# One layer norm spread over the first attention steps, two projections moved forward, and another order in the step of the widest tile

### What is the reference?

```python
x = x + 0.5 * ffn(layernorm(x))
x = x + attn(layernorm(x))
x = x + 0.5 * ffn(layernorm(x))

def attn(x):
    q, k, v = (einsum('bsd,dnh->bsnh', x, w) for w in (wq, wk, wv))
    q, k = rope(q) / sqrt(128), rope(k)
    p = softmax(where(causal, einsum('bqnh,bknh->bnqk', q, k), -1e30))
    return einsum('bqnh,nhd->bqd', einsum('bnqk,bknh->bqnh', p, v), wo)
```

### Which lines change?

It has two parts.

The first is the passage from the first FFN to the attention. The statistics of the last chunk go to the end of VectorE's step 1, the normalisation to step 2, its transposes to TensorE's steps 3 and 4 (into bank 6), the high and low parts to steps 4 and 5. The normalised chunk gets a buffer of its own, where it was in a buffer of probabilities. The projection of step 0 goes into the end of the FFN, between the two halves of the last `down_a`, and that of step 2 into step 0. On VectorE the low part of the correction (`dm_low_part`) goes ahead of a low part of the rotation, and the update of x ahead of a multiplication by the cosine.

The second is the step in which the widest tile (i = 7, 1024 keys) has its scores. TensorE turns tile 5 right after these scores, ahead of the values or the output projection. ScalarE writes the high parts of tile 4 ahead of the two half swaps of the projection of step 6. VectorE writes the low parts of tile 4 ahead of the maximum of tile 7.

```diff
+LAST_NORM_AT = 2
+            xn_last = sbuf(st, "xn_last", [P, CT, D])
-        xn_last = probs[3][:].rearrange("p (a d) -> p a d", a=CT)
+        def widest_next(t):
+            return t % SEQ_TILES == SEQ_TILES - 2
# POOL, attention
+                    if first and t == LAST_NORM_AT:
+                        layer_norm(2 * CHUNKS - 1)
# ACT, attention
+                    if 0 < t < STEPS and widest_next(t - 1):
+                        before = side_work(p, t - 1, first, last)
+                        if before:
+                            swap_halves(before[2], misc_bank(t - 1))
-                    if first and t == 0:
-                        layer_norm_high(2 * CHUNKS - 1, CHUNKS - 1)
-                    if side and side[0] == "proj":
+                    if first and LAST_NORM_AT + 2 <= t < LAST_NORM_AT + 2 + KT:
+                        layer_norm_high(2 * CHUNKS - 1, CHUNKS - 1, (PV_BANK, PV_BANK), (t - LAST_NORM_AT - 2,))
+                    if side and side[0] == "proj" and not widest_next(t):
                         swap_halves(side[2], misc_bank(t))
# DVE, end of the first FFN
-                    if f == 0:
-                        rope_low_part(dve, 0, 0, 0)
                     dm_low_part(g)
                     if f == 0:
+                        rope_sum(1, 1)
+                        rope_low_part(dve, 0, 0, 0)
+                        rope_low_part(dve, 1, 0, 1)
                         rope_cos(2, 2, FIRST_PROJECTIONS[2])
-                        rope_sum(1, 1)
-                        rope_low_part(dve, 1, 0, 1)
-                        rope_cos(3, 3, FIRST_PROJECTIONS[3])
                     update_x(g, c)
             ffn(0)
+            rope_cos(3, 3, FIRST_PROJECTIONS[3])
             split_pair("v", 0)
             rope_sum(2, 2)
-            dve.wait_ge(x_updated, 2 * CHUNKS)
-            dve.nop(nofuse=True)
-            layer_norm_stats(2 * CHUNKS - 1, CHUNKS - 1)
-            layer_norm(2 * CHUNKS - 1, CHUNKS - 1, dst=xn_last)
# DVE, attention
+                    widest = t < STEPS and widest_next(t - 1)
+                    if tile and widest:
+                        turned_low(*tile)
                     if t < STEPS:
                         view, a, n = score_view(t % 2, t % SEQ_TILES)
...
-                    if first and t == 0:
-                        layer_norm_low(2 * CHUNKS - 1, CHUNKS - 1)
+                    if first and LAST_NORM_AT + 2 <= t < LAST_NORM_AT + 2 + KT:
+                        layer_norm_low(2 * CHUNKS - 1, CHUNKS - 1, (PV_BANK, PV_BANK), (t - LAST_NORM_AT - 2,))
+                    if tile and not widest:
+                        turned_low(*tile)
...
+                    if first and t == LAST_NORM_AT - 1:
+                        dve.wait_ge(x_updated, 2 * CHUNKS)
+                        dve.nop(nofuse=True)
+                        layer_norm_stats(2 * CHUNKS - 1, CHUNKS - 1)
+                    if first and t == LAST_NORM_AT:
+                        layer_norm(2 * CHUNKS - 1, CHUNKS - 1, dst=xn_last)
# PE, end of the FFN
-                for j in range(2):
-                    down_a(last, FULL, j)
+                down_a(last, FULL, 0)
+                if f == 0:
+                    pe.wait_ge(silu_done, 2 * HT * CHUNKS)
+                    pe.wait_ge(gate_weighed, 2 * HT * CHUNKS)
+                    side(0, 0, True, False)
+                down_a(last, FULL, 1)
# PE, attention (bank_free: the first use of bank 7 waits for x_updated)
+                    if t < STEPS:
+                        scores(p, t, first)
                     if first and t == 0:
-                        side(p, t, first, last)
-                        scores(p, t, first)
-                        layer_norm(2 * CHUNKS - 1, xn_last)
-                    else:
-                        if t < STEPS:
-                            scores(p, t, first)
+                        side(p, 2, first, last)
+                    elif tile and widest:
+                        turn(*tile)
+                    if not (first and t in (0, 2)):
                         side(p, t, first, last)
...
-                    if tile:
+                    if tile and not widest:
                         turn(*tile)
+                    if first and LAST_NORM_AT + 1 <= t < LAST_NORM_AT + 1 + KT:
+                        turn_last(t - LAST_NORM_AT - 1)
```

More of the change, by code:

```diff
@@ L221, in build @@
             xn_odd = sbuf(st, "xn_odd", [P, CT, D])
+            sbuf(st, "before_v1", [P, CT, D])
+            xn_last = sbuf(st, "xn_last", [P, CT, D])
         x_loaded = [sem(f"x_loaded{c}") for c in range(CHUNKS)]
@@ L616, in _ @@
                 rope_sin(k, k // 2)
-                if k == 2:
-                    layer_norm(2 * CHUNKS - 1)
             attention(0, True, False)
@@ L637, in keep_logits, with layer_norm_high @@
                 act.activation(logitsT(c), ps[0:EXPERTS, LOGIT_BANKS[c], :], ACT.Copy).then_inc(logitsT_kept, 1)
-            def layer_norm_high(n, c, banks=(OUT0, OUT1)):
-                for kt in range(KT):
+            def layer_norm_high(n, c, banks=(OUT0, OUT1), kts=range(KT)):
+                for kt in kts:
                     act.wait_ge(xn_turned, KT * n + (kt + 1))
@@ L892, in layer_norm, with layer_norm_low @@
                     ins.then_inc(xn_ready, 1)
-            def layer_norm_low(n, c, banks=(OUT0, OUT1)):
-                for kt in range(KT):
+            def layer_norm_low(n, c, banks=(OUT0, OUT1), kts=range(KT)):
+                for kt in kts:
                     dve.wait_ge(xn_high, KT * n + (kt + 1))
@@ L1196, in norm_early, with turned_low @@
                     layer_norm_low(n, c, LN_BANKS[c])
+            def turned_low(q, s):
+                i = s % SEQ_TILES
+                half = P * (i % 2)
+                for n, (slot, count) in enumerate(tile_groups(i)):
+                    dve.wait_ge(pT_high, groups_before(q, s) + n + 1)
+                    bank = T_BANK + (GROUPS_AT[i] + n) % 2
+                    low(dve, pT_l[i // 2 % 2][:, slot:slot + count, half:half + P],
+                        ps[:, bank, 0:P * count].rearrange("p (a b) -> p a b", a=count),
+                        pT_h[i // 2 % 2][:, slot:slot + count, half:half + P]).then_inc(pT_ready, 1)
             def attention(p, first, last):
@@ L1211, in attention @@
                         invert_sum(p, t, first)
+                    tile = tile_of_step(p, t, T_LAG + 1, first)
+                    widest = t < STEPS and widest_next(t - 1)
+                    if tile and widest:
+                        turned_low(*tile)
                     if t < STEPS:
@@ L1225, in attention @@
                         rope_low_part(dve, 2 + t, 0, 2 + t)
-                    if first and t == 0:
-                        layer_norm_low(2 * CHUNKS - 1, CHUNKS - 1)
-                    tile = tile_of_step(p, t, T_LAG + 1, first)
-                    if tile:
[L1230 to L1238, removed]
+                    if first and LAST_NORM_AT + 2 <= t < LAST_NORM_AT + 2 + KT:
+                        layer_norm_low(2 * CHUNKS - 1, CHUNKS - 1, (PV_BANK, PV_BANK), (t - LAST_NORM_AT - 2,))
+                    if tile and not widest:
+                        turned_low(*tile)
                     side = side_work(p, t, first, last)
@@ L1325, in bank_free @@
                 elif bank == MISC_BANKS[-1]:
-                    pe.wait_ge(xnT_ready, KT * 2 * CHUNKS)
+                    pe.wait_ge(x_updated, 2 * CHUNKS)
             def project(index, u, k, bank):
@@ L1625, in weigh @@
                 need(pe, o_ready, index)
+                if index == 0:
+                    pe.wait_ge(xnT_ready, KT * 2 * CHUNKS)
                 if first_unit:
@@ L1655, in project_out, with turn_last @@
                 bank_user[bank] = "o", index
+            def turn_last(kt):
+                pe.wait_ge(xn_ready, 2 * CHUNKS)
+                if kt > 0:
+                    pe.wait_ge(xnT_ready, KT * (2 * CHUNKS - 1) + kt)
+                for tt in range(CT):
+                    ins = pe.transpose(ps[:, PV_BANK, P * tt:P * tt + P], xn_last[:, tt, P * kt:P * kt + P], ident[:])
+                ins.then_inc(xn_turned, 1)
             def attention(p, first, last):
@@ L1661, in attention @@
                 for t in range(STEPS + (DRAIN_STEPS if last else 0)):
+                    widest = t < STEPS and widest_next(t - 1)
+                    tile = tile_of_step(p, t, T_LAG, first)
+                    if t < STEPS:
+                        scores(p, t, first)
                     if first and t == 0:
-                        side(p, t, first, last)
-                        scores(p, t, first)
-                        layer_norm(2 * CHUNKS - 1, xn_last)
-                    else:
-                        if t < STEPS:
-                            scores(p, t, first)
+                        side(p, 2, first, last)
+                    elif tile and widest:
+                        turn(*tile)
```

(6 more changed lines are left out.)

### Where does the old version spend its time?

The page is one execution under the profiler, slowest core; times in us unless marked ns, Lnnn a source line. Parts: engine busy times, 40 slices in busy tenths (PEclk is TensorE's granted clock), DMA queues, the critical chain, the costliest instruction groups (busy, mean ns, idle before and its releaser), DMA issues.

```text
span 1499.6 us, 25599 instructions
## 1 busy us (share of the span) xinstructions
PE 1420.6 (95%) x8912; PEld 1265.2 (84%) x8912; DVE 1058.1 (71%) x2368; ACT 906.9 (60%) x1881; POOL 786.6 (52%) x701
## 2 busy tenths in 40 slices
PE   5899999699999999999999999999999987899998
PEld 4688888588999899999989998999899975788886
DVE  7567776877767776777677777776776776575665
ACT  3534443577767767777677667776776653444433
POOL 4555444355555555565555555555555543655443
PEclk9899999899999999999999999999999999999999
DMA  4000001000000000000000000000000030000000
GB/s 165 1 1 1 1 1 50 22 8 16 8 8 8 15 8 8 15 8 8 15 1 8 23 1 8 22 1 8 8 1 2 1 110 1 0 15 1 15 15 15
DMA packets 11422, 23.40 MB, mean 16 GB/s; under 512 B 928, under 2 KB 5024, under 8 KB 11168
## 3 DMA queue, kind: packets, MB, share of 16 engines
q1 hardware_dynamic: 11296, 21.78, 4.4%
HBM read 19.68 MB, written 2.10 MB: 15 GB/s over the span
## 4 chain that ended last, share of the span: by engine, by line
PE 84%; DVE 11%; issue 3%; ACT 1%; POOL 1%; DMA 0%; DVEq 0%; ACTq 0%; POOLq 0%
PE ps L1278 24%; PE ps L1280 24%; PE ps L1279 24%; PE ps L1619 9%; DVE ps L1217 2%; DVE pT_l L314 1%; DVE mixed L1020 1%; DVE hid L1010 1%; PE ps L1291 1%; DVE stats L870 1%; DVE hid L997 0%; DVE spread L889 0%; POOL um_l L314 0%; DVE xn L889 0%; DVE part_sum L1036 0%
## 5 line engine op out<-in xcount | busy, mean ns | idle before, releaser
L597 POOL TENSOR_SCALAR probs<-probs,inv_sum 128x128 f32<-128x128 f32 (+7 forms) x256 | 213.2, 833 | 383.0 <-DVE inv_sum L1173 382.9
L1217 DVE CUSTOM_DVE_ANT_0 ps<-ps,causal 128x128 f32<-128x128 f32 (+7 forms) x256 | 195.0, 762 | 210.9 <-PE ps L1280 209.2
L825 ACT ACTIVATE probs<-ps,neg_max 128x128 f32<-128x128 f32 (+7 forms) x256 | 189.1, 739 | 79.3 <-DVE neg_max L1217 79.3
L314 POOL TENSOR_TENSOR hid_l<-hid,hid_h 128x512 fp32r<-128x512 f32 x80 | 107.5, 1344 | 182.8 <-ACT hid_h L680 182.8
L314 DVE TENSOR_TENSOR pT_l<-ps,pT_h 128x512 fp32r<-128x512 f32 (+3 forms) x384 | 200.7, 550 | 2.3 <-ACT pT_h L804 1.9
L804 ACT ACTIVATE pT_h<-ps 128x512 fp32r<-128x512 f32 (+3 forms) x384 | 174.3, 490 | 37.2 <-PE ps L1619 34.7
L586 POOL TENSOR_TENSOR rot_sin<-swapped,rope 128x512 f32<-128x512 f32 x128 | 165.4, 1293 | 54.7 <-ACT swapped L781 54.7
L1619 PE MATMUL ps<-ident,probs 128*128 128x128 f32 x1152 | 170.6, 275 | 21.7 <-DVE pT_l L314 19.3
L1280 PE MATMUL ps<-pT_h,v_l 128*128 128x256 f32 (+1 forms) x640 | 179.2, 280 | 0.0
L1279 PE MATMUL ps<-pT_l,v_h 128*128 128x256 f32 (+1 forms) x640 | 179.1, 280 | 0.0
L1278 PE MATMUL ps<-pT_h,v_h 128*128 128x256 f32 (+1 forms) x640 | 178.2, 278 | 0.8 <-DVE oA_l L314 0.8
(11 more groups left out here) (184 smaller groups left out, 4068.4 us busy)
## 6 DMA issues: line engine op xcount, KB each, us to landing
w_raw<-attn_w SPq DMA_DIRECT2D x32, 256.0 KB, 2.7
w_in<-ffn_w SPq DMA_DIRECT2D x12, 576.0 KB, 8.6
x_sb<-x_in SPq DMA_DIRECT2D x4, 512.0 KB, 5.5
out<-x_sb SPq DMA_DIRECT2D x3, 512.0 KB, 2.9
rope<-rope_w SPq DMA_DIRECT2D x1, 1024.0 KB, 7.9
w_in<-ffn_w SPq DMA_DIRECT2D x2, 264.0 KB, 4.9
expand_raw<-expand_w SPq DMA_DIRECT2D x2, 256.0 KB, 7.8
out<-x_sb SPq DMA_DIRECT2D x2, 256.0 KB, 2.1
```

The lines of the kernel that those rows point to most:

```text
L314: return eng.tensor_tensor(dst, src, high.bitcast(F32), ALU.subtract)
L597: pool.tensor_scalar(probs[s % 4][:, 0:n], probs[s % 4][:, 0:n], inv_sum[:, s % 4:s % 4 + 1], 1.0, ALU.mult, ALU.mult).then_inc(probs_read ...
L825: act.activation(probs[t % 4][:, 0:a * n].rearrange("p (a n) -> p a n", a=a), view, ACT.Exp, bias=neg_max[:, t % 4:t % 4 + 1], scale=-1.0, ...
L1217: dve.tensor_tensor_reduce(out=view, in0=view, in1=causal[:, SEQ - a * n:].rearrange("p (a n) -> p a n", a=a), scale=-SCALE, scalar=HUGE, ...
```

### How fast was the old version?

| what | before |
|---|---|
| median of 3 runs | 1498.7 us (1498.55 to 1500.48) |
| profiled execution | 1501.39 us, its span 1499.6 us |
| granted TensorE clock, mean | 0.985 |
| TensorE (PE) busy | 1420.6 us (95%) |
| VectorE (DVE) busy | 1058.1 us (71%) |
| ScalarE (ACT) busy | 906.9 us (60%) |
| GpSimd (POOL) busy | 786.6 us (52%) |
| TensorE in the chain that ended last | 84% of the span |

### Did it help?

Slower: a run takes 0.63% more time than it did.

The changed kernel takes 1509.84 us (median of 7 runs, 1505.71 to 1513.21) against 1500.48 us (median of 7, 1497.87 to 1503.47) for the kernel before. The ratio is 1.0063, with a 95% interval of 1.0047 to 1.0078: it is slower by some 9 us, 0.6%.

The account below looks back on a forecast made before the run. TensorE, busy for 95% of the span, was taken to bound the kernel. 1498.7 less 12 us (widest steps) and 5 us (passage) gave 1481.7, said as 1482 us, between 1474 and 1493, with 0.93 for faster.

Parts of the forecast that it names:

- That TensorE waits for low parts of tile 4 in the widest step, 0.52 us each, and that writing them ahead of the maximum ends this: Attention, transposes of tile 5: 32 waits of 0.52 us, 16.7 us in all, go when VectorE writes these low parts earlier.
- That only a quarter of it would come back, where the steps with values have their exponential later: Widest steps with values: exponential of tile 7 and parts of tile 5 some 0.9 us later; about 12 us of gain stay.
- That the later half swap would be harmless, as bank 7 is free in time: Widest step: the later half swap ends during TensorE's transposes, which last 0.85 us, so bank 7 should be free in time.
- That the passage gives 5 us: First FFN to attention: TensorE's waits of 6.32 and about 2 us go; 5 of these 8 us counted, VectorE having hardly a gap.
- The strongest way to slower: Widest tiles: ScalarE's later exponential of tile 7 delays the following step by 0.7 us, passage gains nothing: 1504 us; slower 0.04.

### Why was the prediction wrong?

The forecast was 1482 us, 17 us under before: 12 us from the widest steps and 5 us from the passage from the first FFN to the attention. Measured were 9 us over. Both terms had the wrong sign: the new order of the widest steps alone made the kernel 5.0 us slower, and the passage alone some 6 us. In the steps that make values, the work put behind the high and low parts of tile 4 (half swap, values, exponential) came 0.6 us late and held TensorE two steps later for 0.76 us; at the passage VectorE stood 4.88 us for one short instruction of GpSimd.

A sequence is the eight steps of one batch and head, its widest step the last of them. The widest step makes values in every second sequence and projects the output in the others.

**That TensorE waits for low parts of tile 4 in the widest step, 0.52 us each, and that writing them ahead of the maximum ends this** was right in its place. The 32 waits summed to 16.8 us, close to the 16.7 reckoned, though 0.61 us stood in the steps with output and only 0.34 in those with values. Where the step projects the output, that wait is gone, and where it makes values it is 0.17 us instead of 0.34. The widest step itself is shorter by 0.55 and 0.45 us.

**That only a quarter of it would come back, where the steps with values have their exponential later** is a step that failed, and with it the largest term. It was right that the steps with values are the weak ones, and that values, exponential and parts of tile 5 come late there (by 0.66 us, where 0.9 was reckoned). But it took ScalarE's exponential alone for the carrier of the delay, and it set the loss at a quarter of the gain, 4 us, without following the delay on to the next point where TensorE needs something. With the new order in the output steps alone, a pair of sequences took 0.38 us less than before; with it in all widest steps it took 0.24 us more. So a step with output wins 0.4 us and a step with values loses 0.6 us (by estimate from these lengths 16 x 0.39 = 6 us won and 15 x 0.63 = 9 us lost), and over the attention the order costs: alone it made the kernel 5.0 us slower (1504.46 against 1499.48 us).

How the loss arises can be read in one widest step with values. First the kernel before (the step's scores begin at 515.67 us):

```profile
516.77 0.59 ACT L781 ACTIVATE swapped<-ps 64x512 f32<-64x512 f32 x1
517.44 1.29 POOL L586 TENSOR_TENSOR rot_sin<-swapped,rope 128x512 f32<-128x512 f32 x1 [0.17 <-ACT swapped L781]
...
519.93 1.02 POOL L597 TENSOR_SCALAR probs<-probs,inv_sum 128x896 f32<-128x896 f32 x1
...
520.70 0.79 DVE L1160 TENSOR_TENSOR rot<-rot,rot_sin 128x512 f32<-128x512 f32 x1
520.71 0.87 ACT L804 ACTIVATE pT_h<-ps 128x512 fp32r<-128x512 f32 x2
...
525.96 1.06 PE L1619 MATMUL ps<-ident,probs 128*128 128x128 f32 x8
```

The changed kernel (the step begins at 518.75 us):

```profile
520.47 0.59 ACT L787 ACTIVATE swapped<-ps 64x512 f32<-64x512 f32 x1
...
521.14 1.28 POOL L592 TENSOR_TENSOR rot_sin<-swapped,rope 128x512 f32<-128x512 f32 x1 [0.80 <-ACT swapped L787]
...
523.36 1.11 ACT L835 ACTIVATE probs<-ps,neg_max 128x1024 f32<-128x1024 f32 x1
523.50 0.69 DVE L318 TENSOR_TENSOR v_l<-ps,v_h 128x512 fp32r<-128x512 f32 x1 [1.69 <-ACT v_h L797]
523.65 1.01 POOL L603 TENSOR_SCALAR probs<-probs,inv_sum 128x896 f32<-128x896 f32 x1
...
524.44 0.76 DVE L1168 TENSOR_TENSOR rot<-rot,rot_sin 128x512 f32<-128x512 f32 x1
524.45 0.87 ACT L810 ACTIVATE pT_h<-ps 128x512 fp32r<-128x512 f32 x2
...
529.67 1.07 PE L1639 MATMUL ps<-ident,probs 128*128 128x128 f32 x8 [0.76 <-DVE pT_l L318]
```

From the start of the step, the half swap ends 0.62 us later than before (at 2.31 instead of 1.69), and so the sine product, the low part and the division of tile 6 on GpSimd are late as well; that division ends at 5.91 instead of 5.28. VectorE, held by the values' low part, comes to its rotation sum when that division already runs, and the sum ends 0.54 us after it, at 6.45 instead of 5.82. From there the 0.63 us go from hand to hand: VectorE's low parts of tile 5 and its next multiplication by the cosine, ScalarE's half swap of that and its high parts of tile 6, VectorE's low parts of these each start 0.62 or 0.63 us later than before. TensorE stands 0.76 us at the transposes of tile 7, two steps further on, and starts them at 10.92 instead of 10.29. The 0.45 us that this step itself was shorter was only an earlier arrival at the next wait.

Experiments took part of this back. With GpSimd's division of tile 6 moved ahead of the sine product, the sequence behind such a step got 0.10 us shorter. With VectorE's low part of the product with the values also put ahead of that of the new values, so that VectorE reaches the sum 0.34 us sooner, it was 0.26 us; this second reordering without the moved division gave nothing. So 0.10 of the 0.63 us is the meeting of GpSimd and VectorE, and another 0.16 is VectorE's own delay, which that meeting hid. The other 0.37 us was not taken apart. With both reorderings VectorE waits for ScalarE's high parts of tile 5, 0.66 us late behind the late values; with the exponential and these parts put first instead, which brings them 1.0 us sooner, nothing was gained either, as VectorE was then held by the sum. So two chains are late by nearly the same amount and hide one another. No run put the half swap back alone, or joined all three reorderings.

**That the later half swap would be harmless, as bank 7 is free in time** looked at one of the two that wait for it, TensorE, which needs the bank. The bank was no matter: TensorE does not wait for the swap in these steps. The other one, GpSimd, which reads the swapped halves, starts its sine product 0.63 us later and passes that on to its division.

**That the passage gives 5 us** failed outright: with the passage alone changed the kernel took 1506.93 us against 1499.48 us, and the trace has 6.0 us of that in the passage. The forecast did say that VectorE had hardly a gap there, and that normalisation and statistics fall into short steps. The term it left out is a wait that the new place creates. The reciprocal deviation, 1.02 us on GpSimd, was put at the end of GpSimd's second step, behind a division, a sine product and a low part of a rotation. VectorE stood 4.88 us for it, and as it writes the maxima and low parts of these steps, TensorE stood 5.18 us. With the deviation at the head of that step, and nothing else altered in the changed kernel, the stretch from the first projection to the third sequence took 82.0 us, as before the change, instead of 86.9 to 88.5; the kernel took 1506.57 us. This one place in GpSimd's list cost all that the passage lost, with the lower granted clock behind the stand included (0.90 for 20 us with the passage alone changed, 1.00 with the deviation moved). Even without it nothing was won: TensorE's waits from the first projection to the start of the second sequence then summed to 13.7 us, against 13.6 us before, only in other places (2.80 and 2.72 us for divisions, where it had been 0.71 and 1.56; 2.2 us for values' low parts). That fits a passage that is bound by the chain through VectorE, ScalarE and GpSimd, with TensorE's earlier projections no part of it; this was read from the traces and not tried.

**The range and the slower side.** The strongest way to slower was put at 1504 us, by a loss behind ScalarE's late exponential in every widest step and a passage that gains nothing. The direction of both is what happened, but only half of the widest steps lose, putting the exponential first changed nothing by itself (the sequences behind the steps with values stayed at 30.30 us, as in the changed kernel), and the passage did not stay even but lost 6 us.

### What carries over to other kernels?

When an engine's wait is removed by reordering, follow everything that was put later, to each of its readers, until it reaches the bounding engine again: an earlier arrival there is worth nothing if the next thing it needs is late by more. An engine with in-order work that is idle on average can still hold up the rest through one short instruction that stands behind long ones; put what others wait for at the head of its step. When two chains are about equally late, undoing one shows nothing, and only experiments that pair the fixes tell them from causes that don't matter.

### What did the runs show of the hardware?

VectorE's rotation sum reads two tiles and writes one, all in SBUF. It takes 0.68 to 0.69 us when GpSimd does nothing. When a GpSimd instruction is already running, it shows as busy, but ends 0.54 to 0.55 us after that instruction's end: so it was in 74 of the 76 sums of the changed kernel that began with more than 0.1 us of such an instruction left, and durations of 0.76, 0.79 and 1.13 us are this. The other two began 0.04 us after a division and took 0.68 and 0.70 us, and in the kernel before 23 sums that began within 0.06 us of a division did the same; there it is the division that is long (0.88 to 0.90 us for 128x128 elements, where others took 0.36 to 0.40). No idle time and no releaser in the profile says so: the wait stands inside the instruction's own duration. The Trainium skill, page "SBUF — State Buffer", section "Who interferes with whom", says that a VectorE instruction with two SBUF inputs contends with a GpSimd instruction that reads SBUF, that the ports they share are an exclusive lock, and that the order of issue decides who is blocked. The traces agree, with the 0.54 us beside it. A step that projects the output shows the other order: there, in the changed kernel, the sum began 0.14 us before the division of tile 6, and the division took 1.46 us instead of 1.01:

```profile
494.09 0.71 DVE L1168 TENSOR_TENSOR rot<-rot,rot_sin 128x512 f32<-128x512 f32 x1
...
494.23 1.46 POOL L603 TENSOR_SCALAR probs<-probs,inv_sum 128x896 f32<-128x896 f32 x1
```

So it was in 15 of the 16 steps of this kind; in the kernel before the division had come first, and the sum took 0.81 to 0.92 us in 14 of them. By the trace this is why the late half swap did no harm in those steps: VectorE reached its sum before the division. No run tried it by itself.
